# A setup rearranged: clears on ScalarE, lag sums by sign, and more tokens loaded at once

### What does this kernel compute?

```python
def _s4d(u, ...):                       # u: (b*t, f, c), a convolution along the 64 channels
    dtA = (-exp(log_A_real) + 1j * A_imag) * exp(log_dt)[:, None]
    Cbar = (C_re + 1j * C_im) * (exp(dtA) - 1.0) / A
    K = 2.0 * einsum('hn,hnl->hl', Cbar, exp(dtA[:, :, None] * arange(L))).real
    y = causal_conv(u, K) + u * Dskip[:, None]          # by FFT in the reference
    y = gelu(y)
    y = einsum('ch,bhl->bcl', Wout, y) + bout           # 161 -> 322 rows
    return y[:, :H] * sigmoid(y[:, H:])
x = s4d(x) + x
g = sigmoid(conv1x1(layernorm(x, w0, b0), Wg, bg))
x = conv1x1(x, Wi, bi)
y = conv3x1(layernorm(x * g, w1, b1), Wc, bc)
```

### Which lines change?

- ScalarE clears the two off-diagonal parts of toep and the gate blocks (it copies a broadcast zero); VectorE clears Rw. GpSimd clears only the parts of kpad that the sums leave free at first, and Rg after the setup.
- TensorE adds Dskip at lag 0 (a product with the identity) and sums the real and the imaginary products into the same bank, the second with select times -1. VectorE's subtraction and GpSimd's addition are gone. The ten matmuls that were issued after the sums come ahead of them.
- GpSimd's low parts of the weights wait for the last products, and its part of G for the last sums and the end of the setup.
- ScalarE issues a Silu on one column ahead of Tanh and Sin.
- The five loads of Rg (left out of the diff below) move with the store of the gate rows to the sync queue, behind the late tokens.
- A part of the scratch moves from x1 to the free end of G, FIRST_LATE goes from 11 to 6: 113 frequencies of tokens are loaded at the start, on ScalarE's queue, and 48 after the setup. The store of the gate rows stands after the Toeplitz loads and ahead of the late tokens.

```diff
...
 TOKEN_ROWS = (0, 96, TK)
-FIRST_LATE = 11
+FIRST_LATE = 6
 GATE_AT = (6, 9, 12)
...
         spare = sb("spare", [P, 1])
+        zero = sb("zero", [P, 1])
         table_load = sb("table_load", [P, 1])
...
+        G_LATE = -(-XSLOTS * GP * TK // C)
         zf = z[:, :, :].rearrange("p a b -> p (a b)")
         xf = x1[:, :, :].rearrange("p a b -> p (a b)")
-        used = {"x": 0, "z": 0}
+        late = G[:, G_LATE:, :].rearrange("p q c -> p (q c)")
+        homes = {"x": (xf, C * F), "z": (zf, C * F), "late": (late, (PAIRS - G_LATE) * C)}
+        used = {where: 0 for where in homes}
...
             used[where] += n
-            assert used[where] <= C * F
-            piece = (xf if where == "x" else zf)[:, at:at + n]
+            home, size = homes[where]
+            assert used[where] <= size
+            piece = home[:, at:at + n]
             return piece.rearrange("p (a b) -> p a b", a=a) if b else piece
...
         rest_raw, rest_hi, rest_diff = (scratch("x", O2) for _ in range(3))
-        gate_raw = scratch("x", 2, FPAD)
-        bg_raw = scratch("x", C)
-        bi_raw = scratch("x", P)
-        tabf = scratch("x", 2, 2 * C)
-        tabr = [scratch("x", 2, 2 * C) for _ in range(2)]
+        gate_raw = scratch("late", 2, FPAD)
+        bg_raw = scratch("late", C)
+        bi_raw = scratch("late", P)
+        tabf = scratch("late", 2, 2 * C)
+        tabr = [scratch("late", 2, 2 * C) for _ in range(2)]
         tab = scratch("x", 2, NSP * C).bitcast(BF16).rearrange("p a (r c) -> p a r c", c=C)
-        bip = [scratch("x", P // 2).bitcast(BF16) for _ in range(3)]
-        bis = [scratch("x", P) for _ in range(4)]
+        bip = [scratch("late", P // 2).bitcast(BF16) for _ in range(3)]
+        bis = [scratch("late", P) for _ in range(4)]
+        minus_select = scratch("late", HQ)
...
         g_src = stats[:, :, :].rearrange("p s k -> p (s k)")
-        G_LATE = -(-XSLOTS * GP * TK // C)
         F_EARLY = 2 * GP * FIRST_LATE
...
                 sp.dma_start(x_first[r][:, 0:n_pairs, :], xc[0, :, q0:q0 + n_pairs, :]).then_inc(first_x_in[r], 16)
-            sp.dma_start(x1[0:TK, F_EARLY:F, :], xt[0, :, F_EARLY:F, :]).then_inc(tokens_in, 16)
-
...
                 sp.wait_ge(lags_stored[q0 // KPAIRS], 16)
-                if part == 0:
-                    sp.wait_ge(blocks_cleared, 1)
                 for h in range(2):
...
                 hs = slice(KCH * k, min(HN, KCH * (k + 1)))
-                sp.wait_ge(lags_ready, k + 1)
+                sp.wait_ge(lags_evacuated, k + 1)
                 sp.dma_start(kdram.rearrange("(h q) l -> q h l", q=HQ)[:, hs, :], kpad[0:HQ, hs, :]).then_inc(lags_stored[k], 16)
...
+            sp.wait_ge(gate_rows_ready, 1)
+            for a, n in ((0, P), (1, FPAD - P)):
+                sp.dma_start(bass.AP(rdram.tensor, a * P * C, [[C, n], [FPAD * C, 2 * NSP], [1, C]]),
+                             tab[0:n, a, :, :]).then_inc(gate_rows_stored, 16)
             sp.wait_ge(setup_done, 2)
             sp.wait_ge(gate_rows_stored, 32)
-            sp.dma_start(x1[0:TK, 0:F_EARLY, :], xt[0, :, 0:F_EARLY, :]).then_inc(first_tokens_in, 16)
+            for r0, r1 in zip(TOKEN_ROWS, TOKEN_ROWS[1:]):
+                sp.dma_start(x1[r0:r1, 0:F_EARLY, :], xt[0, r0:r1, 0:F_EARLY, :]).then_inc(first_tokens_in, 16)
...
-            step(pool.memset(kpad[0:HQ, :, :], 0.0))
             step(pool.memset(half[:, :], 0.5))
-            pool.memset(toep[:, :, :], 0.0).then_inc(blocks_cleared, 1)
-            pool.wait_ge(blocks_cleared, 1)
-            pool.memset(Rg[:, :], 0.0).then_inc(blocks_cleared, 1)
-            pool.wait_ge(blocks_cleared, 2)
-            step(pool.memset(gates[:, :, :].bitcast(F32), 0.0))
-            step(pool.memset(Rw[:, :], 0.0))
-            step(pool.memset(Lsrc[:, :], 0.0))
-            step(pool.memset(Lsrc[:, WIN + K_ONE:WIN + K_ONE + 3], 1.0))
-            pool.wait_ge(weights_in, 16 * 7)
-
-            step(pool.tensor_tensor(G[:, G_LATE:, :], packed_part("WgT").unsqueeze(1).to_broadcast([P, PAIRS - G_LATE, C]),
-                                    packed_part("w0c")[:, G_LATE:PAIRS].unsqueeze(2).to_broadcast([P, PAIRS - G_LATE, C]),
-                                    ALU.mult))
+            step(pool.memset(kpad[0:HQ, :, 0:C - 1], 0.0))
+            step(pool.memset(kpad[0:HQ, :, LAGS - 1:], 0.0))
+            pool.wait_ge(power_products_ready, 2 * NKCH)
...
             step(pool.memset(xf[:, C * F:], 0.0))
-
-            for k in range(NKCH):
-                hs = slice(KCH * k, min(HN, KCH * (k + 1)))
-                pool.wait_ge(lags_evacuated, k + 1)
-                k0 = kpad[0:HQ, hs, C - 1]
-                pool.tensor_tensor(k0, k0, ssm_in[0:HQ, 5, hs], ALU.add).then_inc(lags_ready, 1)
-
-            pool.wait_ge(gate_rows_ready, 1)
-            for a, n in ((0, P), (1, FPAD - P)):
-                pool.dma_start(bass.AP(rdram.tensor, a * P * C, [[C, n], [FPAD * C, 2 * NSP], [1, C]]),
-                             tab[0:n, a, :, :]).then_inc(gate_rows_stored, 16)
             pool.memset(rstd[:, :], 0.0).then_inc(setup_done, 1)
+            pool.memset(Rg[:, :], 0.0).then_inc(rank_rows_cleared, 1)
+            step(pool.memset(Lsrc[:, :], 0.0))
+            step(pool.memset(Lsrc[:, WIN + K_ONE:WIN + K_ONE + 3], 1.0))
+            pool.wait_ge(gate_source_in, 32)
             pool.wait_ge(setup_done, 2)
...
                     if s == 0:
-                        pool.wait_ge(tokens_in, 16 * (2 * TOKEN_PARTS * j + 1))
-                        if j == 0:
-                            pool.wait_ge(first_tokens_in, 16)
+                        if j:
+                            pool.wait_ge(tokens_in, 16 * 2 * TOKEN_PARTS * j)
+                        else:
+                            pool.wait_ge(first_tokens_in, 16 * 4)
                     pool.wait_ge(glu_ready, NSUB * j + s + 1)
...
             act.activation(eA, ssm_in[:, 0, :], ACT.Exp).then_inc(exps_ready, 1)
+            act.wait_ge(pool_setup_done, 1)
+            act.activation(table_load[:, :], half[:, :], ACT.Silu)
             act.wait_ge(angles_ready, 1)
...
             act.activation(sh, ang, ACT.Sin, scale=0.5).then_inc(trig_ready, 1)
+            for r0, r1 in zip(TOKEN_ROWS, TOKEN_ROWS[1:]):
+                act.dma_start(x1[r0:r1, F_EARLY:F, :], xt[0, r0:r1, F_EARLY:F, :]).then_inc(first_tokens_in, 16)
+
+            act.wait_ge(zero_set, 1)
+            for h in range(2):
+                r, other = slice(C * h, C * h + C), slice(C - C * h, 2 * C - C * h)
+                act.activation(toep[r, :, other], zero[r, :].unsqueeze(2).to_broadcast([C, PAIRS, C]),
+                               ACT.Copy).then_inc(blocks_cleared, 1)
+            act.activation(toep[C:, PAIRS - 1, C:], zero[C:, :].to_broadcast([C, C]), ACT.Copy).then_inc(blocks_cleared, 1)
...
-            act.wait_ge(pool_setup_done, 5)
+            act.activation(gates[:, 0:WIH, :], zero[:, :].unsqueeze(2).to_broadcast([P, WIH, P]),
+                           ACT.Copy).then_inc(gate_blocks_cleared, 1)
+            act.wait_ge(gate_blocks_cleared, 1)
             act.wait_ge(weights_in, 16 * 7)
...
-            act.wait_ge(pool_setup_done, 1)
+            act.wait_ge(pool_setup_done, 3)
             for k in range(NKCH):
...
-            act.wait_ge(pool_setup_done, 2)
             act.activation(table_load[:, :], half[:, :], ACT.Gelu)
...
             act.wait_ge(setup_done, 2)
-            act.wait_ge(gate_weights_ready, 1)
+            act.wait_ge(gate_weights_ready, 2)
             for j in range(NCHUNK):
...
+            pe.wait_ge(powers_begun, 1)
+            for _ in range(WARM):
+                pe.matmul(ps[:, 7, 0:P], ident[:, :], ident[:, :], start=True, stop=True)
+            pe.wait_ge(minus_select_ready, 1)
             for k in range(NKCH):
                 n = min(KCH, HN - KCH * k)
-                pe.wait_ge(power_products_ready, k + 1)
-                pe.matmul(ps[0:HQ, 2 + k, 0:C * n], packed_part("select"), prod[k % 2][:, 0, 0:n, :].rearrange("p h l -> p (h l)"),
-                          start=True, stop=True).then_inc(lags_summed, 1)
+                o = ps[0:HQ, 2 + k, 0:C * n]
+                pe.matmul(o.rearrange("p (h l) -> p h l", l=C)[:, :, 0], ident[0:HQ, 0:HQ], ssm_in[0:HQ, 5, KCH * k:KCH * k + n],
+                          start=True, stop=False, skip_group_check=True)
+                for m, signs in enumerate((packed_part("select"), minus_select)):
+                    pe.wait_ge(power_products_ready, 2 * k + m + 1)
+                    ins = pe.matmul(o, signs, prod[k % 2][:, m, 0:n, :].rearrange("p h l -> p (h l)"),
+                                    start=False, stop=(m == 1), skip_group_check=True)
+                ins.then_inc(lags_summed, 1)
             pe.wait_ge(lags_evacuated, NKCH)
-
-            for _ in range(WARM):
-                pe.matmul(ps[:, 7, 0:P], ident[:, :], ident[:, :], start=True, stop=True)
+            pe.wait_ge(blocks_cleared, 3)
...
```

(58 more changed lines are left out.)

### What did one profiled run look like?

The page is one execution under the profiler, slowest core; times in us unless marked ns, Lnnn a source line. Parts: engine busy times, 40 slices in busy tenths (PEclk is TensorE's granted clock), DMA queues, the critical chain, the costliest instruction groups (busy, mean ns, idle before and its releaser), DMA issues.

```text
span 700.3 us, 13665 instructions; the slowest of 8 cores (694.9 to 700.3 us)
## 1 busy us (share of the span) xinstructions
PE 611.7 (87%) x4744; PEld 586.5 (84%) x4744; DVE 475.9 (68%) x1010; ACT 438.0 (63%) x972; POOL 429.8 (61%) x484
## 2 busy tenths in 40 slices
PE   1057779999989999999989899999899999799698
PEld 1017778889989999999989899999889999699597
DVE  7992246668876567768775377768775577578766
ACT  2025647568876667678867566678766666288453
POOL 9512079946637489846466399646375699366355
PEclk9999989999999999999999999999999999899799
DMA  8619800020048620010067610100087300000023
GB/s 225 179 39 151 187 29 0 1 73 1 1 125 244 192 83 2 24 48 2 1 207 220 180 36 2 42 30 2 2 243 218 100 1 2 1 1 1 1 106 132
DMA packets 38213, 54.92 MB, mean 78 GB/s; under 512 B 15804, under 2 KB 27606, under 8 KB 37690
## 3 DMA queue, kind: packets, MB, share of 16 engines
q1 hardware_dynamic: 37810, 53.55, 27.4%
q0 software_dynamic: 336, 0.51, 0.4%
HBM read 37.11 MB, written 16.93 MB: 77 GB/s over the span
## 4 chain that ended last, share of the span: by engine, by line
PE 67%; DVE 12%; POOL 7%; DMA 6%; issue 3%; SPq 3%; ACT 2%; DVEq 0%; POOLq 0%
PE ps L919 10%; PE ps L845 6%; PE ps L846 5%; PE ps L847 5%; PE ps L770 5%; POOL x L518 5%; PE ps L807 4%; PE ps L812 4%; PE ps L808 4%; PE ps L809 4%; PE ps L830 4%; PE ps L894 3%; DMA x<-in_xt_dram 3%; PE ps L793 3%; PE ps L856 3%
## 5 line engine op out<-in xcount | busy, mean ns | idle before, releaser
L518 POOL TENSOR_TENSOR x<-x,turn 100x322 f32<-100x322 f32 x128 | 159.2, 1265 | 30.7 <-DVE turn L1200 22.5
L498 POOL TENSOR_TENSOR gates<-G,gates 64x256 fp32r<-64x256 f32 x168 | 119.6, 712 | 85.4 <-ACT gates L596 78.6
L544 POOL TENSOR_TENSOR parts<-turn,parts 128x400 fp32r<-128x400 f32 (+1 forms) x84 | 85.6, 1021 | 66.0 <-ACT parts L685 65.0
L1200 DVE TENSOR_TENSOR turn<-ps,turn 100x322 f32<-100x322 f32 x128 | 63.1, 494 | 72.3 <-ACT turn L605 66.5
L605 ACT ACTIVATE turn<-ps 100x322 f32<-100x322 f32 x128 | 56.1, 439 | 73.1 <-PE ps L812 72.9
L845 PE MATMUL ps<-gates,parts 128*100 128x256 f32 x324 | 96.3, 297 | 3.0 <-DVE parts L1218 1.7
L846 PE MATMUL ps<-gates,parts 128*100 128x256 f32 x324 | 92.0, 284 | 0.0
L847 PE MATMUL ps<-gates,parts 128*100 128x256 f32 x324 | 91.8, 283 | 0.0
L807 PE MATMUL ps<-Wh,parts 128*100 128x322 f32 x256 | 84.6, 330 | 4.4 <-DVE parts L1190 3.6
L1285 DVE TENSOR_TENSOR turn<-ps,w1c 128x400 f32<-128x400 f32 (+1 forms) x84 | 46.9, 558 | 53.3 <-PE ps L894 52.3
L812 PE MATMUL ps<-Wr,parts 101*100 101x322 f32 x256 | 81.2, 317 | 0.0
(11 more groups left out here) (144 smaller groups left out, 1580.8 us busy)
## 6 DMA issues: line engine op xcount, KB each, us to landing
out_dram<-turn SPq DMA_DIRECT2D x80, 200.0 KB, 2.8
xring<-in_xc_dram SPq DMA_DIRECT2D x30, 400.0 KB, 5.1
x<-in_xt_dram SPq DMA_DIRECT2D x60, 192.0 KB
x<-in_xt_dram SPq DMA_DIRECT2D x1, 2200.0 KB
x<-in_xt_dram SPq DMA_DIRECT2D x1, 1825.0 KB
toep<-kdram SPq DMA_DIRECT2D x8, 224.0 KB, 8.0
xring<-in_xc_dram SPq DMA_DIRECT2D x7, 200.0 KB, 5.7
G<-in_xc_dram SPq DMA_DIRECT2D x1, 1400.0 KB, 15.2
```

The source lines that it names most:

```text
L498: pool.tensor_tensor(gates[r, GL + at:GL + at + n, r], G[r, GP * g:GP * g + n, :], gates[r, GH + at:GH + at + n, r].bitcast(F32), ALU.subt ...
L518: pool.tensor_tensor(dst, dst, glu[s % 2][0:TK].rearrange("p c f -> p f c"), ALU.add).then_inc(residual_added, 1)
L544: pool.tensor_tensor(vl[:, g % VSLOTS, 0:n, :], vw[:, g % 2, 0:n, :], vh[:, g % VSLOTS, 0:n, :].bitcast(F32), ALU.subtract).then_inc(v_low ...
```

### What were the times without the change?

| | |
|---|---|
| median (lowest, highest) of 3 runs | 702.67 us (701.06, 760.28) |
| profiled execution: its own time, and its span on the slowest core | 702.73 us, 700.3 us |
| busy: PE, DVE, ACT, POOL | 87%, 68%, 63%, 61% |
| clear of gates by GpSimd (from 16.63 us); VectorE's operations at 17.08 us beside it | 2.88 us; 2.47 us |
| table load of ScalarE ahead of its sines, at 14.50 us | 1.28 us |
| VectorE's product pair and subtraction for a block of lags, at 43.70 us and 44.89 us | 1.15 us, 0.63 us |
| GpSimd's last addition of Dskip, at 50.27 us | 0.28 us |
| gelu of chunk 0 over, first transposes of mixing | 77.76 us |
| DMA share of the stretches 0 to 40, 40 to 50, 50 to 66, 66 to 91 us | 0.68, 0.13, 0.81, 0.84 |

### Did it help?

The edit saved 1.7% of the run time.

The median of four runs went from 703.1 us to 691.63 us; the ratio is 0.9827 with a 95% interval of 0.9808 to 0.9847: faster by 1.7%, some 12 us. The profiled execution took 689.59 us, its span on the slowest core is 687.7 us (before: 702.73 us and 700.3 us). The forecast was 686 us, in a range of 680 to 692 us; the gain is 70% to 75% of the one forecast.

What follows compares the result with a forecast made beforehand. The prediction took the opening's setup chain, with TensorE almost idle, and then the late tokens as the bound. With the first residual addition moved from 88.8 to about 72 us, 702.7 - 16.5 = 686 us, range 680 to 692.

Steps and rivals of the forecast that it cites:

- The late load has fewer bytes: Before mixing: late tokens shrink from 2.2 MB to 1.2 MB, so GpSimd's 7.7 us wait for them mostly goes.
- the stalls of VectorE beside GpSimd's work end: Setup: VectorE's small operations no longer slow beside GpSimd's clears and product; about 14.4 us off the chain.
- the early table load: Setup: ScalarE's function table is loaded early, taking 1.3 us off the chain.
- the lags complete 15 us sooner, near 35.5 us: End of the lag sums in the setup: complete 15 us earlier, near 35.5 us.
- the clears taken off GpSimd are worth their stall: Setup: clears of toep and gates go to ScalarE; with G's product moved, about 14.4 us off the chain.
- the lag stage itself gains little: Lag sums: VectorE's subtraction goes, TensorE needs two products of 0.92 us per block; stage stays at some 11 us.
- the clock in the convolution: Convolution to first gated product: moves from 84 us to about 70 us; no clock change was forecast.
- the times of the late tokens: Late token load after the setup: start near 60 us, landing near 71 us.
- The order of the queue: Late token load stands behind the store of the gate rows, itself queued behind the reload of toep.
- The way to end slower that was named: Crowded DMA engines: late tokens start only near 75 us, land after 90 us; time 704 us. Slower by over 2%: 0.02.
- The sum: Whole kernel: 702.7 - 16.5 = 686 us, with the first residual addition moving from 88.8 us to about 72 us.
- within 2%: Forecast outcome for the whole kernel's time: within 2% of before, chance 0.28, against 0.70 for a larger gain.

### Why was the prediction right in direction and too large in size?

**The main cause of the measured 12 us.** The late tokens are no longer the last thing that mixing waits for. In the kernel before, GpSimd's first residual addition waited 7.72 us for them and started at 88.78 us; after, it waits 3.14 us for VectorE's product and starts at 80.17 us. Without the pause TensorE's clock stays up: from 90 to 100 us the granted clock was 0.66 before and is 1.00 after, which is 2.4 GHz. So three parts make up 11.5 us, the amount by which the transposes after mixing start sooner (132.5 against 144.0 us): 4.0 us from mixing that starts sooner, 4.6 us from the wait, and 2.9 us from the stretch of mixing behind it.

What ended the wait are two edits together, and the prediction named only the first. The late load has fewer bytes (48 frequencies in place of 88), and it is made as 96 and 4 rows in place of 100. In the kernel before, ten of its packets were under way at a time for most of its course, and from the first packet to the last it took 18.0 us. With the early load on the sync queue and 88 late frequencies again, so with the same packets (22,528 bytes, 1.6 us each) in 96 and 4 rows, sixteen were under way at a time, and it took 13.1 us. With 48 frequencies it took 5.9 us and ended at 77.0 us. In that kernel with 88 the first addition waited 7.7 to 9.3 us for tokens on all eight cores, and the granted clock behind it was 0.51. It cost only 2.6 us by the ratios, with intervals that overlap, since the smaller early load let the store of the lags land 5 us sooner. So it is shown, with the early load on the sync queue, that fewer late bytes end the wait; how much of the 12 us each part of the change would bring alone is not, since they work through the same DMA engines.

**Right, and sized too small: the stalls of VectorE beside GpSimd's work end.** 14.4 us were forecast to leave the chain, and 1.3 us with the early table load. VectorE reached the end of its first powers at 15.3 us in place of 33.2 us, 18 us sooner. A part of the difference is a stall that the forecast passed over: three operations at 3.86 us took 1.64 us beside the clear of kpad, and take 0.49 us now.

**Wrong: the lags complete 15 us sooner, near 35.5 us.** This is the step that failed. They were complete at 47.7 us, 2.9 us sooner than before. The forecast had no term for the weights, for which VectorE now has to wait ahead of its products: it waited 15.14 us, until they landed at 30.4 us. TensorE's matmuls on the same loads had started at 13.52 us before. The large token load, issued on ScalarE's queue at 5.3 us, had overtaken weight loads issued before it. Two runs show it. With the token load put back on the sync queue the weights landed at 13.7 us. With it left where it was, and only the load of w_rest (101 rows) made as 96 and 5 rows, they landed at 9.9 us, VectorE did not wait, and the kernel took 684.54 us, a ratio of 0.9711 against 0.9827 for the change. Cutting the token load into eight, with smaller packets (all but its last four rows) and the same bytes, left the weights at 31.0 us. The kernel with the token load on the sync queue took 685.99 us, the number of the forecast, but not by its way: the lags were complete at 32.7 us, the first store of lags then took 18.00 us to land, and the first addition came at 76.1 us and not at 72.

The Trainium skill, "DMA: Bandwidth & Descriptors", section "Why a DMA increments its semaphore by 16 and not by 1", says that the engines used are the largest number up to 16 that divides the slowest dimension of both sides, and that they are the lowest-numbered ones. By that rule 101 rows go to one engine, 100 to ten, 96 to 16, and the last four token rows to four engines, one of them the engine of the 101. The trace agrees as far as it goes, as it does not name the engines: the 101 rows follow each other singly in the kernel before, 100 rows have ten packets under way at a time, 96 and 4 have sixteen. The Trainium skill, "DMA: Bandwidth & Descriptors", section "Queues, rings and completion order", says that an engine serves its queues in turn, a packet of typically 9 to 17 descriptors at a time. Taking turns is what the trace shows; but here one row of w_rest went per token row, mostly at intervals of 2.1 to 2.8 us, and not a group of them.

**Half right: the clears taken off GpSimd are worth their stall.** They brought no gain that was measured: with the clears of toep and gates back on GpSimd the kernel took 690.94 us, a ratio of 0.9835 (0.9751 to 0.9919) against 0.9827, though VectorE's work beside them took 10.2 us again. That interval is some 6 us either way, so a gain or loss of a few us is not excluded. The stall held the token load back until 15.95 us, and with that the weights came at 14.0 us. What the clears are worth once the weights are early was not measured.

**Right: the lag stage itself gains little.** Six blocks took 11.8 us before (38.39 to 50.2 us) and 12.0 us after (35.66 to 47.7 us). TensorE's two products of 0.92 us for a block took the place of VectorE's subtraction.

**Missed: the clock in the convolution.** The forecast took the convolution to pass as before. TensorE had 3.29 us of work from 45 to 50 us, then a pause of 1.9 us, and from 50 to 60 us the granted clock was 0.51 and 0.50 (1.2 GHz), where the kernel before had 1.00. The 136 matmul instructions at the end of the convolution took 17.48 us, against 15.11 us for the same ones at a clock of 1.00 for most of the way, with the token load on the sync queue: 2.4 us. Ten matmuls put ahead of the convolution in that kernel brought nothing, since TensorE then waited 10.5 us for data.

**Off: the times of the late tokens.** Start near 60 us and landing near 71 us were forecast; the load was issued at 68.84 us, as everything ahead of it came later, and its last packet ended at 77.0 us on the slowest core. The order of the queue, with the load behind the store of the gate rows, was read rightly. The way to end slower that was named, with late tokens landing after 90 us, did not come; the crowding of the DMA engines came at the start, on the weights.

**The sum.** The first addition was put at 72 us and came at 80.2 us, a miss of 8.2 us. The clock behind it gave 2.9 us that the sum did not hold. So 16.5 us became 11.2 us by this sum, against some 12 us measured, and the time lies at the upper end of the range, with "within 2%" where "faster by over 2%" had the larger chance. That the time is inside the range is luck in part: the 2.9 us were in no term, and without them the sum gives 694 us, outside it.

### What carries over to other kernels?

When a stall of an engine is taken away, look up what its next instruction needs and when that lands, and what else the shorter chain sends out sooner: here it sent 2.8 MB ahead of the last rows of a small load. A large load on a second queue overtook small ones issued earlier on the first (the weights landed at 30.4 us, and at 13.7 us with it behind them on the first), and a small load whose rows went one at a time was what it held up; look at the row counts, and split off the odd rows (96 and 5 in place of 101). If several waits of an opening share the same DMA engines, moving bytes from its end to its start can pay less than the wait it removes: here 2.6 us for a wait of some 5 us.

### What did the runs show that was not expected?

- A load of 101 rows of 1,288 bytes (130 KB) kept the weights from landing until 30.4 us beside a large load on another queue. After a split into 96 and 5 rows they landed at 9.9 us beside the same load, sooner than the 13.7 us that they took unsplit with the large load moved behind them on the first queue.
- Where the lags were ready early, a store of 14 KB took 13.4 to 18.0 us from issue to landing, with large loads ahead of it in its own queue. It is the longest wait left in the opening of the fastest kernel tried.
- A load of 2.2 MB in one load of 100 rows had ten packets under way at a time and was waited for 22.34 us; as 96 and 4 rows, the same packets of 1.6 us went sixteen at a time and were waited for 15.70 us. The Trainium skill, "DMA: Bandwidth & Descriptors", section "Why a DMA increments its semaphore by 16 and not by 1", puts 100 rows on 10 engines and 96 on 16, and the counts agree. The traffic ahead of the two loads differs too, so not all of the 6.6 us need be the split.
- On seven of eight cores a token load issued at 5.5 to 6.1 us sent its first packet at 9.2 to 10.3 us once w_rest was split; in the changed kernel, issued at 5.3 to 6.1 us, at 6.4 to 8.5 us. Why is open.
